# Cutting the last pair's second layer norm and quantising into pieces, and giving turns and products other banks

## The chip, the cores and the metric

The kernel runs on one NeuronCore of a Trainium2 chip. The metric is the device time of one execution in microseconds. The engines are PE (TensorE), DVE (VectorE), ACT (ScalarE), POOL (GpSimd) and SP, which only issues transfers. Each takes its instructions in the written order and waits on semaphores that the others raise.

## What is computed

The input x has 2048 rows of 128 float32. The reference is, cut to its core:

```
y = layernorm(x)
q, k, v = y @ Wq, y @ Wk, y @ Wv            # 16 heads of 64
a = softmax(q k^T / 8 + causal mask) v       # per head, 2048 x 2048
x = x + a @ Wo + bo
s = max(act_scale, 1e-5)
z = clip(round(layernorm(x) / s), -127, 127) * s
out = x + z @ (ternary_weight - 1)^T + bias  # 128 x 128
```

## The kernel before

The 16 heads are worked on as 8 pairs. A pair's queries are cut into four blocks of 512 rows. For each block the keys are walked in tiles of 128, up to the diagonal: 4, 8, 12 and 16 tiles for blocks 0 to 3, so a pair has 40 **units**. The main loop (`all_steps`) runs through **steps**: step s of a pair works on its unit s, and each engine has its own function `step` that says what it does there. For a unit PE makes the scores of both heads (L602, L605) into one of two banks `st`, ACT takes the exponential into one of five tiles `probs` (L727), POOL masks the diagonal tile (L1073), POOL and DVE add the tiles up into `acc` (POOL L1098; DVE L868 for one head, in blocks 2 and 3 and a few others), and PE multiplies them by v into the bank `o_ps` (L623, two units at every even step). "Items" are the products that only serve to find each row's largest logit: PE writes them into the two banks `max`, and DVE reduces them (L837). Items run 22 units ahead, so in the last pair the last of them is made at step 17, and the `max` banks aren't used after it.

Everything else is an **event** at a fixed step (tables `EVENTS` and, for the last pair, `LAST_EVENTS`), and all events go through one bank, `misc`: before an event PE waits until the event before it has left the bank (`event_gone`, `prev_event`). In the last pair these are, for each block: "sum" (PE adds the rows of `acc`, L539; then DVE turns, inverts, spreads and divides, L812 to L828, which ends with `o_scaled`), "out" (PE adds up the attention output of all pairs, 8 small products, L547 and L553; DVE adds it to x, L914, and measures mean and variance, L887 and L890), then ACT's square root (L716), DVE's second normalisation (`normalise_again`: four small instructions, then four of L337) and `quantise` (L930 to L942), "qturn" (PE transposes the quantised block, L565; ACT copies it, L711) and "prod" (PE multiplies by the ternary weights, L570; DVE adds the result, L804; SP writes the block out, L477). The events "out" are at steps 12, 18, 30 and 44, "sum" 3 at step 42, and after step 39 no unit is left. With "out" of block b at step s, the root comes at s + 2, the normalisation at s + 3 and the quantising at s + 4.

## Time and profile before

| | |
|---|---|
| median of 3 runs | 939.0 us (936.93 to 945.23) |
| profiled execution | 944.65 us, span of its trace 942.9 us |
| PE busy | 865.0 us, 92% of the span |
| DVE busy | 753.2 us, 80% |
| ACT, POOL busy | 413.1 and 498.6 us |
| stretch of the last pair that the change touches | from about 834 us to the end at 942.9 us |

Times in the trace count from the start of the span. A wait is read as the idle time of an engine ahead of an instruction, with the engine and line that released it. The granted clock of PE is 1.00 at 2.4 GHz and 0.50 at 1.2 GHz; a stretch between them holds both.

### The profile page before, as it was taken

To read this page: it belongs to the slowest core of one execution; us is meant where nothing else is said; L and a number is where in the kernel's file an instruction comes from. 1 tells how busy PE (TensorE), PEld (TensorE's weight loads), DVE (VectorE), ACT (ScalarE), POOL (GpSimd) and SP (SyncE) were. 2 spreads that over 40 slices of the span, in tenths; PEclk is the share of its full clock that TensorE was granted. 3 is DMA by queue.
4 is the path that set the end of the run, shared out by engine and by line. 5 is a ranking of instruction groups with operands and counts; after the bars stand their busy time and mean duration, and the time that the engine had idled before them with its cause. 6 is when DMAs were issued, how large, how long until landed. Compare 5 with 4: busy or idle time off the path is not lost.

```text
span 942.9 us, 13023 instructions
## 1 busy us (share of the span) xinstructions
PE 865.0 (92%) x3929; PEld 508.9 (54%) x3929; DVE 753.2 (80%) x1771; ACT 413.1 (44%) x605; POOL 498.6 (53%) x474
## 2 busy tenths in 40 slices
PE   4778999999999999999999999999999999978873
PEld 2444555555656555556565555556565555545432
DVE  7546889869887889879887888889887988779484
ACT  2522454345544543445543453455444444435241
POOL 5533645665466545665367446664466436645350
PEclk9968999999999999999999999999999999999886
DMA  3110211101100111110000120111000120100000
GB/s 92 34 22 2 48 23 56 24 21 23 34 6 18 47 29 52 23 37 17 23 13 12 48 79 2 23 43 30 6 16 23 23 79 1 23 12 1 23 0 22
DMA packets 27908, 26.27 MB, mean 28 GB/s; under 512 B 11200, under 2 KB 19136, under 8 KB 27328
## 3 DMA queue, kind: packets, MB, share of 16 engines
q1 hardware_dynamic: 27840, 25.46, 10.9%
q8 instruction: 31, 0.51, 0.2%
q14 instruction: 37, 0.30, 0.1%
HBM read 3.28 MB, written 1.05 MB: 5 GB/s over the span
## 4 chain that ended last, share of the span: by engine, by line
PE 64%; DVE 17%; issue 8%; ACT 4%; POOL 3%; POOLq 0%; DVEq 0%; ACTq 0%
PE o_ps L623 18%; PE max L586 13%; PE st L602 10%; PE st L605 10%; DVE part_max L837 5%; PE misc L560 3%; POOL acc L1098 2%; PE misc L539 2%; ACT probs L727 2%; PE misc L520 1%; DVE acc L864 1%; DVE ky_1a L789 1%; PE misc L507 1%; DVE recip L812 1%; DVE misc L820 1%
## 5 line engine op out<-in xcount | busy, mean ns | idle before, releaser
L1098 POOL TENSOR_TENSOR acc<-acc,probs 128x512 f32<-128x512 f32 (+5 forms) x256 | 339.7, 1327 | 218.2 <-ACT probs L727 203.0
L727 ACT ACTIVATE probs<-st 128x1024 f32<-128x1024 f32 (+1 forms) x320 | 280.8, 896 | 388.7 <-PE st L605 387.1
L837 DVE TENSOR_REDUCE part_max<-max 128x1 f32<-128x512 f32 x384 | 254.4, 683 | 51.0 <-PE max L586 47.0
L623 PE MATMUL o_ps<-probs,v 128*64 128x512 f32 (+3 forms) x1280 | 274.6, 548 | 2.2 <-POOL probs L1073 1.0
L868 DVE TENSOR_TENSOR acc<-acc,probs 128x512 f32<-128x512 f32 (+1 forms) x192 | 154.6, 805 | 5.0 <-ACT probs L727 3.2
L623 PEld LDWEIGHTS o_ps<-probs,v 128*64 128x64 f32 x1280 | 77.8, 137 | 131.2 <-issue 92.6
L1094 POOL TENSOR_TENSOR acc<-probs 128x512 f32<-128x512 f32 (+2 forms) x32 | 54.0, 1687 | 114.7 <-ACT probs L727 114.7
L1073 POOL TENSOR_SCALAR_AFFINE_SELECT probs<-probs 128x256 f32<-128x256 f32 x128 | 61.0, 477 | 65.7 <-ACT probs L727 63.7
L842 DVE TENSOR_REDUCE part_max<-max 128x1 f32<-128x256 f32 (+1 forms) x188 | 76.6, 407 | 16.7 <-PE max L586 16.3
L843 DVE CUSTOM_DVE_ANT_0 junk<-max,mask_qk 128x128 f32<-128x128 f32 x252 | 70.5, 280 | 7.7 <-PE max L586 6.7
L602 PE MATMUL st<-qx_1a,kx_1a 128*128 128x512 f32 (+2 forms) x160 | 61.5, 385 | 2.4 <-issue 2.4
L586 PE MATMUL max<-kx_0a,qx_0a 128*128 128x512 f32 (+2 forms) x158 | 56.6, 430 | 5.7 <-DVE part_max L837 3.4
L586 PE MATMUL max<-kx_0b,qx_0b 128*128 128x512 f32 (+2 forms) x158 | 55.5, 417 | 5.2 <-DVE part_max L837 3.9
L602 PE MATMUL st<-qx_0a,kx_0a 128*128 128x512 f32 (+2 forms) x160 | 59.9, 374 | 0.3 <-issue 0.3
L586 PE MATMUL max<-kx_1b,qx_1b 128*128 128x512 f32 (+2 forms) x160 | 52.3, 401 | 8.1 <-DVE part_max L837 7.8
L602 PE MATMUL st<-qx_1b,kx_1b 128*128 128x512 f32 (+2 forms) x160 | 59.2, 370 | 0.0
L602 PE MATMUL st<-qx_0b,kx_0b 128*128 128x512 f32 (+2 forms) x160 | 58.9, 368 | 0.0
L586 PE MATMUL max<-kx_1a,qx_1a 128*128 128x512 f32 (+2 forms) x160 | 54.5, 418 | 4.8 <-DVE part_max L837 4.2
L586 PEld LDWEIGHTS max<-kx_1b,qx_1b 128*128 128x128 f32 x160 | 27.6, 188 | 36.9 <-DVE part_max L837 21.3
L586 PEld LDWEIGHTS max<-kx_0b,qx_0b 128*128 128x128 f32 x158 | 28.4, 193 | 35.2 <-DVE part_max L837 24.2
L812 DVE STREAM_TRANSPOSE recip<-misc 128x512 f32<-128x512 f32 x32 | 22.8, 711 | 30.1 <-PE misc L540 30.1
L586 PEld LDWEIGHTS max<-kx_0a,qx_0a 128*128 128x128 f32 x158 | 28.5, 196 | 29.2 <-issue 12.2
(161 smaller groups left out, 1369.1 us busy)
## 6 DMA issues: line engine op xcount, KB each, us to landing
v<-xn SPq DMA_DIRECT2D x4, 1024.0 KB, 5.2
kx_0a<-kx_0a SPq DMA_DIRECT2D x16, 128.0 KB, 2.2
kx_0b<-kx_0b SPq DMA_DIRECT2D x16, 128.0 KB, 2.3
kx_1a<-kx_1a SPq DMA_DIRECT2D x16, 128.0 KB, 2.2
kx_1b<-kx_1b SPq DMA_DIRECT2D x16, 128.0 KB, 2.3
x_sb<-in_L_attn_x SPq DMA_DIRECT2D x4, 256.0 KB, 4.5
qy_0a<-qx_0a SPq DMA_DIRECT2D x8, 128.0 KB, 2.2
qy_0b<-qx_0b SPq DMA_DIRECT2D x8, 128.0 KB, 2.3
```

The costliest lines, as they stand in the source:

```text
L586: pe.matmul(to[:, 0:w], qx[pair.parity][h][:, BLOCK * b + P * r:BLOCK * b + P * (r + 1)], kx[pair.parity][h][:, BLOCK * ch:BLOCK * ch + w] ...
L602: pe.matmul(to[:, c0:BLOCK], kx[pair.parity][h][:, keys], qx[pair.parity][h][:, BLOCK * b + c0:BLOCK * (b + 1)], start=True, stop=False, s ...
L605: mm = pe.matmul(to[:, c0:BLOCK], ky[pair.parity][h][:, keys], qy[b % 2][h][:, c0:BLOCK], start=False, stop=True, skip_group_check=True)
L623: mm = pe.matmul(o_ps[HEAD * h:HEAD * (h + 1), c0:BLOCK], v_sb[pair.parity][:, j, HEAD * h:HEAD * (h + 1)], probs[u % RING][:, h, c0:BLOCK ...
L727: act.activation(probs[u % RING][:, :, c0:BLOCK], st_ps[u % 2][:, :, c0:BLOCK], ACT.Exp, scale=SCALE).then_inc(probs_done, 1)
L837: dve.tensor_reduce(part_max[:, b, row, ch:ch + 1], logits[:, :], AX.X, ALU.max).then_inc(max_taken, 1)
L842: dve.tensor_reduce(part_max[:, b, row, b:b + 1], logits[:, 0:P * r], AX.X, ALU.max)
L843: dve.tensor_tensor_reduce(out=junk[row % 2][:, :], in0=logits[:, P * r:P * (r + 1)], in1=mask_qk[:, :], scale=1.0, scalar=LOWEST, op0=ALU ...
L868: dve.tensor_tensor(to[:, c0:BLOCK], to[:, c0:BLOCK], probs[u % RING][:, B, c0:BLOCK], ALU.add).then_inc(acc_shared, 1)
L1073: pool.affine_select(out=tile, in_=tile, compare_op=ALU.is_ge, fill=0.0, base=0, pattern=[[0, 2], [1, P]], channel_multiplier=-1).then_inc ...
L1094: pool.tensor_tensor(to[:, :, c0:BLOCK], probs[(u - 1) % RING][:, heads, c0:BLOCK], probs[u % RING][:, heads, c0:BLOCK], ALU.add).then_inc ...
L1098: pool.tensor_tensor(to[:, :, c0:BLOCK], to[:, :, c0:BLOCK], probs[u % RING][:, heads, c0:BLOCK], ALU.add).then_inc(acc_pool, 1)
```

## The change

It touches the last pair alone. Turns ("qturn") are written into the first `max` bank and products ("prod") into the second, and the last "out" into `o_ps`; these no longer wait for `misc`. Each turn and product waits for its own bank's reader, and for all items to be taken. The turns are now at steps 27, 31, 39 and 49 (before 21, 25, 37, 49), the products at 28, 33, 43 and 50 (before 22, 27, 38, 50). In each "out" the four products with the identity come first, and then, behind the wait for `o_scaled`, the four with Wo. DVE's work on a block is cut into "measure", "normalise", "round" and "clip", each at a step of its own (`LAST_WORK`). The memset of `quant` moves from ahead of the normalisation into "clip". ACT takes one root for blocks 0 and 1 at step 21, and one each for block 2 (step 33) and block 3 (step 45).

```diff
@@ -96,2 +96,10 @@
-    21: ("qturn", 0, 0), 22: ("prod", 0, 0), 25: ("qturn", 0, 1), 27: ("prod", 0, 1), 37: ("qturn", 0, 2),
-    38: ("prod", 0, 2), 49: ("qturn", 0, 3), 50: ("prod", 0, 3),
+    27: ("qturn", 0, 0), 28: ("prod", 0, 0), 31: ("qturn", 0, 1), 33: ("prod", 0, 1), 39: ("qturn", 0, 2),
+    43: ("prod", 0, 2), 49: ("qturn", 0, 3), 50: ("prod", 0, 3),
+}
+LAST_ROOTS = {21: (0, 1), 33: (2,), 45: (3,)}
+LAST_WORK = {
+    18: ("measure", 0), 20: ("measure", 1), 23: ("normalise", 0), 24: ("normalise", 1), 25: ("round", 0),
+    26: ("clip", 0), 28: ("round", 1), 29: ("clip", 1), 32: ("measure", 2), 35: ("normalise", 2),
+    36: ("round", 2), 37: ("clip", 2), 45: ("measure", 3), 46: ("normalise", 3), 47: ("round", 3), 48: ("clip", 3),
@@ -369 +377 @@
-                if got:
+                if got and got[0][0] not in ("qturn", "prod"):
@@ -381,0 +390,6 @@
+        def last_bank(kind, arg):
+            if kind == "out":
+                return o_ps if arg == BLOCKS - 1 else misc
+            return max_ps[("qturn", "prod").index(kind)]
@@ -527 +541,7 @@
-                if before:
+                if kind in ("qturn", "prod"):
+                    pe.wait_ge(max_taken, PAIRS * ITEMS)
+                    wait(pe, drained[kind], arg or None)
+                    if kind == "prod":
+                        pe.wait_ge(drained["qturn"], arg + 1)
+                elif before and not (kind == "out" and pair.is_last and arg == BLOCKS - 1):
@@ -544,0 +565,3 @@
+                    to = last_bank(kind, arg)
+                    if arg == BLOCKS - 1:
+                        pe.wait_ge(o_copied, BLOCKS * PAIRS)
@@ -547,7 +570,8 @@
-                        pe.matmul(misc[:, at], yT[:, BLOCK * arg:BLOCK * (arg + 1)][:, at], ident[:, :],
-                                  start=True, stop=False, skip_group_check=True)
-                        if r == 0:
-                            pe.wait_ge(o_scaled, BLOCKS * (PAIRS - 1) + arg + 1)
-                            if arg == 0:
-                                wait(pe, wo_in[pair.parity], wo_loads(pair))
-                        mm = pe.matmul(misc[:, at], o_norm[:, at], wo_sb[pair.parity][:, :], start=False, stop=True,
+                        pe.matmul(to[:, at], yT[:, BLOCK * arg:BLOCK * (arg + 1)][:, at], ident[:, :],
+                                  start=(r == 0), stop=False, skip_group_check=True)
+                    pe.wait_ge(o_scaled, BLOCKS * (PAIRS - 1) + arg + 1)
+                    if arg == 0:
+                        wait(pe, wo_in[pair.parity], wo_loads(pair))
+                    for r in range(PER_BLOCK):
+                        at = slice(P * r, P * (r + 1))
+                        mm = pe.matmul(to[:, at], o_norm[:, at], wo_sb[pair.parity][:, :], start=False, stop=True,
@@ -565 +589 @@
-                        mm = pe.transpose(misc[:, P * r:P * (r + 1)], quant[:, P * r:P * (r + 1)], ident[:, :])
+                        mm = pe.transpose(last_bank(kind, arg)[:, P * r:P * (r + 1)], quant[:, P * r:P * (r + 1)], ident[:, :])
@@ -570 +594 @@
-                        mm = pe.matmul(misc[:, P * r:P * (r + 1)], quantT[:, P * r:P * (r + 1)], twT[:, :],
+                        mm = pe.matmul(last_bank(kind, arg)[:, P * r:P * (r + 1)], quantT[:, P * r:P * (r + 1)], twT[:, :],
@@ -711 +735,2 @@
-                    act.copy(quantT[:, :], misc[:, :]).then_inc(drained["qturn"], 1)
+                    wait(act, filled["prod"], arg or None)
+                    act.copy(quantT[:, :], last_bank(kind, arg)[:, :]).then_inc(drained["qturn"], 1)
@@ -772,3 +797,3 @@
-                    for kind, of, arg in events_at(pair, s - 2):
-                        if kind == "out" and of.is_last:
-                            take_root(slice(PER_BLOCK * arg, PER_BLOCK * (arg + 1)), 2 + arg + 1)
+                    if s in LAST_ROOTS:
+                        bs = LAST_ROOTS[s]
+                        take_root(slice(PER_BLOCK * bs[0], PER_BLOCK * (bs[-1] + 1)), 2 + bs[-1] + 1)
@@ -804 +829 @@
-                    dve.tensor_tensor(xn[:, ts, :], misc.rearrange("p (t d) -> p t d", d=DIM), x_sb[:, ts, :],
+                    dve.tensor_tensor(xn[:, ts, :], last_bank(kind, arg).rearrange("p (t d) -> p t d", d=DIM), x_sb[:, ts, :],
@@ -897 +921,0 @@
-                dve.wait_ge(var_done, n)
@@ -914 +938 @@
-                dve.tensor_tensor(x2, misc.rearrange("p (t d) -> p t d", d=DIM), x2, ALU.add
+                dve.tensor_tensor(x2, last_bank("out", b).rearrange("p (t d) -> p t d", d=DIM), x2, ALU.add
@@ -915,0 +940,2 @@
+            def measure_again(b):
@@ -917 +943 @@
-                measure(ts)
+                measure(block_tiles(b))
@@ -920,5 +946,5 @@
-                ts = block_tiles(b)
-                dve.wait_ge(filled["qturn"], b) if b else None
-                dve.memset(quant[:, :], 0.0)
-                invert_roots(ts, 2 + b + 1)
-                link(normalise(dve, ts))
+                roots = [bs for t, bs in sorted(LAST_ROOTS.items())]
+                for n, bs in enumerate(roots):
+                    if bs[0] == b:
+                        invert_roots(range(PER_BLOCK * b, PER_BLOCK * (bs[-1] + 1)), 2 + n + 1)
+                link(normalise(dve, block_tiles(b)))
@@ -926 +952 @@
-            def quantise(b):
+            def round_off(b):
@@ -933,0 +960,3 @@
+            def clip(b):
+                ts = block_tiles(b)
@@ -934,0 +964,2 @@
+                dve.wait_ge(filled["qturn"], b) if b else None
+                dve.memset(quant[:, :], 0.0)
@@ -1008,6 +1039,9 @@
-                    for kind, of, arg in events_at(pair, s - 3):
-                        if kind == "out" and of.is_last:
-                            normalise_again(arg)
-                    for kind, of, arg in events_at(pair, s - 4):
-                        if kind == "out" and of.is_last:
-                            quantise(arg)
+                    work, b = LAST_WORK.get(s, (None, None))
+                    if work == "measure":
+                        measure_again(b)
+                    elif work == "normalise":
+                        normalise_again(b)
+                    elif work == "round":
+                        round_off(b)
+                    elif work == "clip":
+                        clip(b)
```

PE in the last pair, around steps 24 to 26. `v` in these rows is the buffer in which the quantised block lies, `misc<-acc,ones` is "sum" 2. Before, from the scores of unit 25 on:

```order
L602 MATMUL st<-qx_1a,kx_1a 128x512 [waits probs_done]
L605 MATMUL st<-qy_1a,ky_1a 128x512
L602 MATMUL st<-qx_1b,kx_1b 128x512
L605 MATMUL st<-qy_1b,ky_1b 128x512
L565 MATMUL misc<-ident,v 128x128 [waits quant_done,drained_prod]
L565 MATMUL misc<-ident,v 128x128 x3
```

The turn of block 1 stands ahead of the scores of unit 26. Now, from "sum" 2 on:

```order
L559 MATMUL misc<-acc,ones 64x512 [waits acc_pool,acc_shared,drained_shift]
L560 MATMUL misc<-acc,ones 64x512
L626 MATMUL st<-qx_1a,kx_1a 128x512 [waits probs_done]
L629 MATMUL st<-qy_1a,ky_1a 128x512
L626 MATMUL st<-qx_1b,kx_1b 128x512
L629 MATMUL st<-qy_1b,ky_1b 128x512
L589 MATMUL max<-ident,v 128x128 [waits quant_done,max_taken]
L589 MATMUL max<-ident,v 128x128 x3
```

The first turn (block 0) is behind "sum" 2 and the scores of unit 27, and no transpose stands before them.

DVE around steps 15 and 16 of the last pair, before (L868 and L837 are the adding up and the items, L828 ends the division of "sum" 1):

```order
L828 TENSOR_TENSOR o_norm<-o_raw,misc 128x512 [waits filled_out,o_copied,spread_done]
L922 MEMSET v 128x512
L899 RECIPROCAL inv<-root 128x4 [waits root_done,var_done]
L900 SCALAR_TENSOR_TENSOR fix<-mean_var,inv 128x4 [waits chain]
L902 SCALAR_TENSOR_TENSOR fix<-fix,root 128x4 [waits chain]
L904 RECIPROCAL inv<-fix 128x4 [waits chain]
L337 TENSOR_SCALAR xn<-x_sb,mean_var,inv 128x128 [waits chain]
L337 TENSOR_SCALAR xn<-x_sb,mean_var,inv 128x128 x3
L837 TENSOR_REDUCE part_max<-max 128x1 [waits max_made,chain]
L837 TENSOR_REDUCE part_max<-max 128x1 [waits max_made]
L868 TENSOR_TENSOR acc<-acc,probs 128x512 [waits acc_shared,probs_done]
L930 TENSOR_SCALAR xn<-xn,columns 128x512
```

Normalisation and quantising of block 0 stand between the items of steps 15, 16 and 17. Now the same place of the items has none of them, and the work on block 0 begins at step 23:

```order
L893 TENSOR_TENSOR acc<-acc,probs 128x256 [waits acc_shared,diagonal_done]
L923 RECIPROCAL inv<-root 128x8 [waits root_done]
L924 SCALAR_TENSOR_TENSOR fix<-mean_var,inv 128x8 [waits chain]
L926 SCALAR_TENSOR_TENSOR fix<-fix,root 128x8 [waits chain]
L928 RECIPROCAL inv<-fix 128x8 [waits chain]
L345 TENSOR_SCALAR xn<-x_sb,mean_var,inv 128x128 [waits chain]
L345 TENSOR_SCALAR xn<-x_sb,mean_var,inv 128x128 x3
L893 TENSOR_TENSOR acc<-acc,probs 128x128 [waits acc_shared,diagonal_done,chain]
L345 TENSOR_SCALAR xn<-x_sb,mean_var,inv 128x128 x4
L956 TENSOR_SCALAR xn<-xn,columns 128x512 [waits chain]
L958 TENSOR_SCALAR v<-xn,columns 128x512 [waits chain]
L959 TENSOR_SCALAR v<-xn 128x512
L889 TENSOR_TENSOR acc<-probs 128x512 [waits filled_sum,probs_done,chain]
```

Blocks 0 and 1 are normalised one behind the other (L345 is the line that was L337), behind the adding up of unit 22, and round 0 (L956 to L959) is split from clip 0.

PE at the end of the last pair, now:

```order
L589 MATMUL max<-ident,v 128x128 [waits quant_done,drained_qturn,max_taken]
L589 MATMUL max<-ident,v 128x128 x3
L647 MATMUL o_ps<-probs,v 64x256 [waits diagonal_done]
L647 MATMUL o_ps<-probs,v 64x256
L647 MATMUL o_ps<-probs,v 64x128 [waits diagonal_done]
L647 MATMUL o_ps<-probs,v 64x128
L559 MATMUL misc<-acc,ones 64x512 [waits acc_pool,acc_shared,drained_out]
L560 MATMUL misc<-acc,ones 64x512
L594 MATMUL max<-twT,v 128x128 [waits drained_qturn,twt_done,drained_prod,max_taken]
L594 MATMUL max<-twT,v 128x128 x3
L570 MATMUL o_ps<-ident,yT 128x128 [waits o_copied,drained_out]
L570 MATMUL o_ps<-ident,yT 128x128 x3
L577 MATMUL o_ps<-wo,o_norm 128x128 [waits o_scaled]
```

The turn of block 2 stands ahead of the last values, its product behind "sum" 3, and the identity products of the last "out" ahead of the wait for `o_scaled`. Before, turn and product of block 2 stood in steps 37 and 38, and all of the last "out" waited for `o_scaled`.

## Rows read from the trace of the kernel before

**Rows 1.** The page, parts 1 and 2: busy us and share; granted clock in slices.

```profile
PE 865.0 (92%) x3929; PEld 508.9 (54%) x3929; DVE 753.2 (80%) x1771; ACT 413.1 (44%) x605; POOL 498.6 (53%) x474
...
PEclk9968999999999999999999999999999999999886
```

**Rows 2.** PE's waits, 825 to 943 us: us in total, times, longest.

```profile
PE misc L565 <- DVE v L939: 12.9, 2, 8.3
PE misc L565 <- DVE xn L804: 3.7, 1, 3.7
PE max L586 <- DVE part_max L837: 3.7, 2, 3.1
PE misc L547 <- DVE o_norm L828: 2.6, 1, 2.6
PE misc L570 <- DVE o_norm L828: 1.9, 1, 1.9
...
PE o_ps L623 <- POOL probs L1073: 1.0, 2, 0.6
PE misc L535 <- DVE x_sb L914: 0.8, 1, 0.8
```

**Rows 3.** Windows: stretch, its us, each engine's busy us, granted PE clock, DMA.

```profile
core 0: us, PE busy (x) PEld busy (x) DVE busy (x) ACT busy (x) POOL busy (x), PEclk, DMA share, GB/s
...
848.00:852.00 4.00, 3.91 (x9) 2.85 (x10) 3.86 (x9) 1.01 (x1) 0.00 (x0) 0.59 0.00 0
...
870.00:873.60 3.60, 0.00 (x0) 0.00 (x0) 3.53 (x5) 0.94 (x1) 1.26 (x1) 0.87 0.00 0
873.60:880.60 7.00, 7.00 (x20) 3.06 (x21) 1.17 (x3) 1.61 (x2) 1.26 (x1) 0.58 0.13 37
880.60:884.00 3.40, 1.49 (x8) 0.96 (x7) 2.86 (x5) 1.02 (x1) 1.07 (x1) 1.00 0.00 0
...
911.00:917.40 6.40, 6.40 (x24) 3.76 (x25) 3.11 (x5) 1.19 (x2) 1.31 (x2) 0.53 0.00 0
```

**Rows 4.** The chain of waits, 800 to 943 us: start, us, what.

```profile
876.42 3.39 PE o_ps L623 x8
879.81 0.43 PE misc L539
...
885.80 1.87 PE o_ps L623 x8
...
889.02 0.23 PE st L605
...
936.99 2.09 PE misc L570 x8
```

**Rows 5.** Timeline of ACT: start, us, instruction, idle before.

```profile
860.35 1.28 ACT L716 ACT_TABLE_LOAD   x1
861.64 0.30 ACT L716 ACTIVATE root<-mean_var,columns 128x4 f32<-128x4 f32 x1
861.96 1.28 ACT L727 ACT_TABLE_LOAD   x1
863.25 0.81 ACT L727 ACTIVATE probs<-st 128x768 f32<-128x768 f32 x1
...
864.42 0.62 ACT L727 ACTIVATE probs<-st 128x512 f32<-128x512 f32 x1
```

**Rows 6.** Timeline of DVE, third block's second normalisation and quantising.

```profile
899.62 0.48 DVE L922 MEMSET v<- 128x512 f32 x1
...
900.78 2.81 DVE L337 TENSOR_SCALAR xn<-x_sb,mean_var,inv 128x128 f32<-128x128 f32 x4
903.63 0.69 DVE L868 TENSOR_TENSOR acc<-acc,probs 128x512 f32<-128x512 f32 x1
904.24 1.50 DVE L930 TENSOR_SCALAR xn<-xn,columns 128x512 f32<-128x512 f32 x1
...
910.12 0.73 DVE L939 COPY_PREDICATED v<-v 128x512 f32<-128x512 int32 x1
```

**Rows 7.** Timeline of POOL in the same stretch.

```profile
903.80 1.65 POOL L1098 TENSOR_TENSOR acc<-acc,probs 128x512 f32<-128x512 f32 x1 [0.55 <-ACT probs L727]
```

**Rows 8.** Timeline of DVE, last block: division, attention added, memset, quantising.

```profile
922.72 0.69 DVE L828 TENSOR_TENSOR o_norm<-o_raw,misc 128x512 f32<-128x512 f32 x1
926.98 0.69 DVE L914 TENSOR_TENSOR x_sb<-misc,x_sb 128x512 f32<-128x512 f32 x1 [3.57 <-PE misc L553]
...
929.05 0.48 DVE L922 MEMSET v<- 128x512 f32 x1
...
930.24 1.11 DVE L337 TENSOR_SCALAR xn<-x_sb,mean_var,inv 128x128 f32<-128x128 f32 x4
931.39 0.49 DVE L930 TENSOR_SCALAR xn<-xn,columns 128x512 f32<-128x512 f32 x1
...
934.36 0.73 DVE L939 COPY_PREDICATED v<-v 128x512 f32<-128x512 int32 x1
```

## The prediction

> **What bounds the kernel now.** The page first: PE is busy for 92% of the span, at full clock in all but the first and last slices [rows 1]. The change touches the last pair alone, so the question is what PE waits for there. The view of PE's waits from 825 us on answers it [rows 2]. Without the tail (the longest wait of the first row, 8.3 us, and 2.6 us for the last division) PE waits 12.9 - 8.3 = 4.6, 3.7, 3.7, 1.9, 1.0 and 0.8 us, 15.7 us together. Nearly all of it is released by DVE, and most at an instruction of the second normalisation, the quantising, or the item behind them. The windows [rows 3] show a second cost: when PE comes back from a wait of 3.1 us or more, its granted clock is near 0.5 for a while, and the same values take 3.39 us in place of 1.87 [rows 4], a factor of 1.81. After the wait of 1.9 us the clock stayed at 1.00 in the window from 880.60 [rows 3].
>
> **What the change takes away, up to the end of "sum" 3.** All six waits: DVE's normalisation no longer stands ahead of the items of steps 16 and 17, turns and products don't wait for `misc`, and "sum" 2 isn't behind a product. 15.7 us. The slow clock behind three of them: a clock of 0.59 over 4.0 us is 3.3 us at the low level, 0.58 over 7.0 us is 5.9, and 0.53 over 6.4 us is 6.0 [rows 3]. PE is busy in all three. Work at the low level costs 1 - 1/1.81 = 0.45 of its time, so 1.5 + 2.6 + 2.7 = 6.8 us. Product 2 moves behind "sum" 3: at full clock 2.09/1.81 = 1.1 us [rows 4]. The other turns and products stay inside the stretch. Sum: 23.6 us.
>
> **What it adds there.** PE's prices at full clock: scores of a full unit 4 x 0.23 = 0.93 us, values of two full units 1.87, a "sum" two pairs of 0.43 = 0.86 [rows 4]; narrower units in proportion.
>
> (1) The root at step 21. ACT takes exponential 21 (0.81 us), a table load, the root and a load (1.28 + 0.30 + 1.28 = 2.9), then exponential 22 (0.62), 4.3 us in all [rows 5]. PE has 2.6 us of work in that time (scores 22 and 23, values 20 and 21) and needs exponential 22 for scores 24: a wait of 1.7 us. The Trainium skill (ScalarE: Activation LUTs, "What ACT_TABLE_LOAD costs") puts a switch of table at about 2.66 us, the load of 1283 ns and a drain of 1380 ns. Here the trace has the load at 1.28 us and the next instruction 0.01 to 0.03 us behind it; by the page's figure this wait would be 2.8 us longer, and I go by the rows.
>
> (2) Turn 0 at step 27. DVE starts normalising once unit 22 is masked and added, 0.6 us after PE begins scores 24. Between there and the end of clip 0 it has one whole block, the normalisation of block 1 and two adds. A whole block took 6.0 us from memset to last write in the undisturbed tail (929.05 to 935.09) [rows 8], and 11.2 us beside POOL's sums, one add of 0.69 included (899.62 to 910.85) [rows 6], where one instruction of 0.49 took 1.50. A normalisation is 1.1 to 2.8 us [rows 6, 8]. So 8.1 to 14.3 us. POOL has no sum in unit 24, and half of the stretch is free of it, so I take 10.0. PE meanwhile has scores 24 to 27 (3.7), values 22 to 25 (2.6) and "sum" 2 (0.9), 7.1 us. The wait is 0.6 + 10.0 - 7.1 = 3.5 us, with ends of 1.6 and 7.8. Behind PE's turn are the scores of unit 28, and on ACT exponential 28 behind the copy: both are in this price. The clock behind it: 1.5 to 2.7 us by the three windows, nothing by the wait of 1.9 us; I take 2.0.
>
> (3) Turn 1 at step 31, products 0 and 1: DVE is free of "sum" 2 about 5 us after clip 0, then has round 1, product 0, an add and clip 1, and PE comes to turn 1 some 13 us after turn 0. That is level; I take nothing, and put it in the range.
>
> (4) The root at step 33 and the last masks: the same counting leaves PE 0.3 and 0.6 us short, 0.9 us.
>
> (5) Turn 2 at step 39. From exponential 34 on, DVE has a block with POOL running all the time, 11.2 us with one add, and one to two adds more: 12.0 us. PE has scores 36 to 39, values 34 to 37 and the wait of (4): 6.7 us. The wait is 5.3 us, ends 1.4 (undisturbed) and 5.9. Clock behind it: turn, values 38 and 39 and "sum" 3 are 2.0 us of work, at the low level 1.6 more.
>
> Sum: 1.7 + 3.5 + 2.0 + 0.9 + 5.3 + 1.6 = 15.0 us.
>
> **The tail.** Before, 3.57 us lay between the last division and the add of the attention [rows 8], eight products on PE at the low clock. Now the four identity products and product 2 (2.0 us at full clock, 3.8 at the low) fill the 2.6 us in which PE waited for the division [rows 2], and four products are left: 0.9 us at full clock, 1.8 at the low, 3.0 if PE comes late too. I take 1.8: a gain of 1.8. The memset no longer runs while ACT takes the last root, and stands in clip 3 instead: 0.4 us lost [rows 8]. The rest of the tail keeps its order. The two table loads and the root that fall away on ACT, and the 1.3 us "measure" of block 0 that moves, cost PE nothing beyond the waits already counted. Transfers keep their number and size; the three early ones leave some microseconds later and end far ahead of the last.
>
> **Sum.** 23.6 - 15.0 + 1.8 - 0.4 = 10.0 us less. The profiled execution took 944.65 us, so it would take 934.6; it is one of the slower ones, and against the median of 939.0 us the same 10.0 us give **929.0 us**.
>
> **The rivals.**
> A. DVE comes early. If POOL's sums hardly touch it, turn 0 waits 1.6 us and the clock stays up (3.9 us more), and turn 2 waits less by up to 3.9 and its clock cost of 1.6. Gain 14 to 19 us: 920 to 925. For it: a wait of 1.9 us left the clock alone. Against: the contended block [rows 6] lay in the same units.
> B. DVE comes late: every piece at its price beside POOL. Turn 0 waits up to 7.8 us, with 2.7 for the clock, and the tail keeps 3.0: gain 10.0 - 4.3 - 0.7 - 1.2 = 4 us, or 7 with half of it: 932 to 935. For it: blocks 0 and 1 now lie back to back in a stretch with block 3's sums.
> C. POOL takes over. Its sum takes 1.65 us beside DVE [rows 7], PE's unit 1.87. If DVE's pieces hold POOL so that a unit takes 2.4 us in the 16 units of block 3, 16 x 0.55 = 8.8 us go: 938. Against: in the last trace POOL waits for ACT ahead of most sums [rows 7].
> D. Slower: the clock doesn't come back between turn 0 and turn 2. Some 30 us of PE work lie there; at the low level they take 24 us more, of which 2 are counted. Then 10.0 - 22 = -12, 951 us; if DVE then catches up and turn 2 costs nothing (6.9 us back), 944. It decides once some 12 us of full-speed work more than I count run at the low level (12 x 0.81 = 10). Against: all three windows come back to 1.00 within 7 us.
>
> **Chances and range.** Forecast 0.42 (926 to 932), A 0.22, B 0.21, C 0.09, D 0.06. The range of 921 to 936 leaves out D, C and the ends of A. A measurement of this kernel tells about 1% (9.4 us, below 929.6) from no change. Faster by more: A and two thirds of the forecast's own range, 0.50. Within 1%: the other third, B, C and part of D, 0.47. Slower: 0.03.
>
> **What would show it.** Right: no wait of PE between the items of step 16 and "out" 1, and a granted clock of 1.00 there; a wait of 1 to 2 us ahead of scores 24, released by ACT; waits on "round" and "clip" only at turns 0 and 2, of 2 to 6 us, each with a dip of the clock; no idle time ahead of "sum" 2; under 3 us between the last division and the last add of attention. Wrong: a wait of over 3 us at turn 1 or a product (then (3) is mis-sized), idle time of POOL gone in block 3 (C), or a clock of 0.5 for more than 7 us at a time (D).

## The result, and the profile after

The change takes the median from 940.16 to 928.68 us; the ratio to the kernel before, timed beside it, is 0.9874 (95% interval 0.9837 to 0.9912), 8 to 15 us. Run again later the medians are 940.68 and 927.62 us and the ratio 0.9856 (0.9835 to 0.9877). The forecast was 929.0 us. One execution of the kernel before (1208 us) and one of the steps alone below (1655.5 us) were disturbed, far longer than all the others, and are left out of ratios and of the medians given here.

The page of the changed kernel, parts 1 and 2 (the columns are those of [rows 1]):

```profile
PE 855.2 (93%) x3929; PEld 503.7 (55%) x3929; DVE 754.5 (82%) x1767; ACT 410.5 (44%) x602; POOL 497.7 (54%) x474
...
PEclk9999999999999999999999999999999999999996
```

The span is 923.3 us against 942.9. Not all of the 19.6 us are the change's. The wait for the row of shifts ahead of the scores of unit 12 of the last pair (released by "issue" in both) marks a point in front of everything that changes. It is at 829.36 us before and at 822.21 us now. What is compared below is therefore the **last stretch**, from those scores to the end: 942.9 - 829.36 = 113.5 us before, 923.3 - 822.21 = 101.1 us now.

PE's waits in the changed kernel, 815 to 924 us (us in total, times, longest), to be held against [rows 2]:

```profile
PE max L589 <- DVE v L970: 17.0, 4, 8.7
PE st L626 <- ACT probs L752: 1.9, 2, 1.6
...
PE max L594 <- ACT v L736: 0.9, 1, 0.9
PE misc L555 <- DVE x_sb L938: 0.8, 1, 0.8
```

The waits at `max` for items and those for `misc` (3.7, 3.7 and 1.9 us) are gone. Of the 17.0 us ahead of turns 8.7 are the last turn's, which waited 8.3 before; the timeline of PE has the others (start, us, then the idle time and what ended it in brackets):

```profile
853.37 0.67 PE L626 MATMUL st<-qx_1a,kx_1a 128*128 128x512 f32 x1 [1.60 <-ACT probs L752]
...
864.42 0.63 PE L589 MATMUL max<-ident,v 128*128 128x128 f32 x4 [1.67 <-DVE v L970]
...
876.51 0.63 PE L589 MATMUL max<-ident,v 128*128 128x128 f32 x4 [0.96 <-DVE v L970]
...
898.72 1.09 PE L589 MATMUL max<-ident,v 128*128 128x128 f32 x4 [5.70 <-DVE v L970]
```

These are the waits for exponential 22 ahead of scores 24, and those at turns 0, 1 and 2. The windows of the changed kernel, as in [rows 3], show the clock behind three of them:

```profile
core 0: us, PE busy (x) PEld busy (x) DVE busy (x) ACT busy (x) POOL busy (x), PEclk, DMA share, GB/s
853.40:856.80 3.40, 3.40 (x13) 1.85 (x13) 2.89 (x11) 1.12 (x2) 2.08 (x4) 0.51 0.00 0
864.40:868.00 3.60, 3.58 (x18) 1.77 (x19) 3.50 (x5) 1.61 (x2) 1.87 (x2) 1.00 0.00 0
898.70:905.30 6.60, 6.58 (x30) 4.28 (x31) 3.88 (x8) 2.45 (x3) 0.00 (x0) 0.55 0.00 0
```

The clock was at its low level behind the first wait (1.60 us) and the last (5.70 us), and up behind turn 0. The timeline of DVE, with the adding up of unit 25 beside POOL, the normalisation of block 2 and the tail, answers to [rows 6, 8]:

```profile
859.29 1.68 DVE L889 TENSOR_TENSOR acc<-probs 128x512 f32<-128x512 f32 x1
...
888.40 3.11 DVE L345 TENSOR_SCALAR xn<-x_sb,mean_var,inv 128x128 f32<-128x128 f32 x4
...
904.84 0.69 DVE L853 TENSOR_TENSOR o_norm<-o_raw,misc 128x512 f32<-128x512 f32 x1
...
906.78 0.69 DVE L938 TENSOR_TENSOR x_sb<-o_ps,x_sb 128x512 f32<-128x512 f32 x1 [0.65 <-PE o_ps L577]
...
909.15 0.18 DVE L923 RECIPROCAL inv<-root 128x4 f32<-128x4 f32 x1 [0.36 <-ACT root L741]
```

From the end of the last division (904.84 + 0.69 = 905.53) to the add of attention (906.78) there are now 1.25 us, before 3.57. The last row waits 0.36 us for ACT's root, which the memset used to hide.

### The profile page after: what moved, and what is told of

It is laid out like the page before. It is cut to its first block, busy times and chain, and to the rows that moved or that the text cites. A ratio compares the mean times of both kernels' runs of the same rounds, so it can differ in the third digit from the quotient of the medians.

```text
span 923.3 us, 13016 instructions
## 1 busy us (share of the span) xinstructions
PE 855.2 (93%) x3929; PEld 503.7 (55%) x3929; DVE 754.5 (82%) x1767; ACT 410.5 (44%) x602; POOL 497.7 (54%) x474
## 4 chain that ended last, share of the span: by engine, by line
PE 66%; DVE 19%; issue 7%; ACT 5%; POOL 2%; DMA 0%; DVEq 0%; ACTq 0%; POOLq 0%
PE o_ps L647 18%; PE max L610 13%; PE st L626 11%; PE st L629 11%; DVE part_max L862 5%; PE misc L584 3%; ACT probs L752 2%; PE misc L559 2%; DVE acc L893 1%; POOL acc L1132 1%; DVE acc L889 1%; PE misc L534 1%; PE misc L521 1%; DVE ky_1a L814 1%; DVE junk L868 1%
## 5 line engine op out<-in xcount | busy, mean ns | idle before, releaser
L647 PE MATMUL o_ps<-probs,v 128*64 128x512 f32 (+3 forms) x1280 | 271.5, 544 | 0.1
L893 DVE TENSOR_TENSOR acc<-acc,probs 128x512 f32<-128x512 f32 (+1 forms) x192 | 160.7, 837 | 5.4 <-POOL probs L1107 3.6
L868 DVE CUSTOM_DVE_ANT_0 junk<-max,mask_qk 128x128 f32<-128x128 f32 x252 | 70.5, 280 | 5.9 <-PE max L610 4.9
L610 PEld LDWEIGHTS max<-kx_1a,qx_1a 128*128 128x128 f32 x160 | 28.2, 188 | 29.0 <-DVE part_max L862 14.6
```

The costliest lines, as they stand in the source:

```text
L610: pe.matmul(to[:, 0:w], qx[pair.parity][h][:, BLOCK * b + P * r:BLOCK * b + P * (r + 1)], kx[pair.parity][h][:, BLOCK * ch:BLOCK * ch + w] ...
L647: mm = pe.matmul(o_ps[HEAD * h:HEAD * (h + 1), c0:BLOCK], v_sb[pair.parity][:, j, HEAD * h:HEAD * (h + 1)], probs[u % RING][:, h, c0:BLOCK ...
L868: dve.tensor_tensor_reduce(out=junk[row % 2][:, :], in0=logits[:, P * r:P * (r + 1)], in1=mask_qk[:, :], scale=1.0, scalar=LOWEST, op0=ALU ...
L893: dve.tensor_tensor(to[:, c0:BLOCK], to[:, c0:BLOCK], probs[u % RING][:, B, c0:BLOCK], ALU.add).then_inc(acc_shared, 1)
```

## The experiments

All start from the changed kernel, but for the kernel before, run again. "Stretch" is always the last stretch, read in the trace of the run, one trace for each. "The repeat" is the changed kernel run once more; its stretch is 102.6 us. The diffs show the entries and lines that matter and not the whole edit; `...` marks what is left out.

### The banks alone, and the steps alone

Banks alone: the old steps and four roots, with `measure_again(arg)` right behind `add_attention(arg)`.

```diff
-    27: ("qturn", 0, 0), 28: ("prod", 0, 0), 31: ("qturn", 0, 1), 33: ("prod", 0, 1), 39: ("qturn", 0, 2),
-    43: ("prod", 0, 2), 49: ("qturn", 0, 3), 50: ("prod", 0, 3),
+    21: ("qturn", 0, 0), 22: ("prod", 0, 0), 25: ("qturn", 0, 1), 27: ("prod", 0, 1), 37: ("qturn", 0, 2),
+    38: ("prod", 0, 2), 49: ("qturn", 0, 3), 50: ("prod", 0, 3),
...
-LAST_ROOTS = {21: (0, 1), 33: (2,), 45: (3,)}
+LAST_ROOTS = {14: (0,), 20: (1,), 32: (2,), 46: (3,)}
...
-    18: ("measure", 0), 20: ("measure", 1), 23: ("normalise", 0), 24: ("normalise", 1), 25: ("round", 0),
-    26: ("clip", 0), 28: ("round", 1), 29: ("clip", 1), 32: ("measure", 2), 35: ("normalise", 2),
-    36: ("round", 2), 37: ("clip", 2), 45: ("measure", 3), 46: ("normalise", 3), 47: ("round", 3), 48: ("clip", 3),
+    15: ("normalise", 0), 16: ("quantise", 0), 21: ("normalise", 1), 22: ("quantise", 1),
+    33: ("normalise", 2), 34: ("quantise", 2), 47: ("normalise", 3), 48: ("quantise", 3),
```

> The changed kernel with its banks (turns and products in the max banks, the last out in o_ps, identity products first), but with the old steps: measured, normalised and quantised where the kernel before does it, turns and products at 21 to 50 as before, four roots. Compared is the stretch from the scores of unit 12 of the last pair to the end: 113.5 us in the trace of before, 101.1 us in that of the change. Theory (the gain is mostly DVE's work taken from ahead of the items and shifted to where PE has work of its own; the banks alone give the waits at misc back in part): the wait of about 3 us ahead of the items of step 17 stays, the wait for product 1 (1.9 us) is gone, the wait at turn 1 shrinks from 3.7 to 1 to 2 us, that at turn 2 stays at 4 to 5 us, tail 1.7 us shorter: stretch 105 to 108 us. Rival (the banks are the whole change): 101 to 103 us.

Measured: stretch 104.7 us, median 932.9 us, ratio 0.9923 (0.9896 to 0.9949). PE's timeline:

```profile
840.26 1.39 PE L607 MATMUL max<-kx_1b,qx_1b 128*128 128x512 f32 x2 [2.59 <-DVE part_max L860]
...
851.78 0.27 PE L552 MATMUL misc<-ident,row_max 128*8 128x128 f32 x1 [2.38 <-DVE x_sb L936]
...
864.83 0.63 PE L586 MATMUL max<-ident,v 128*128 128x128 f32 x4 [1.10 <-DVE v L968]
...
897.42 1.09 PE L586 MATMUL max<-ident,v 128*128 128x128 f32 x4 [4.80 <-DVE v L968]
...
909.22 1.16 PE L574 MATMUL o_ps<-wo,o_norm 128*128 128x128 f32 x8 [1.49 <-DVE o_norm L851]
```

The wait at the items of step 17 is still there (2.59 us), the one ahead of "shift" grew to 2.38 us, turn 1 waits 1.10 us in place of 3.7, product 1 no longer waits. The last row is the last "out", whose four products with Wo wait 1.49 us for the last division, behind the identity products. The mechanism is the one of the theory, the gain somewhat larger than expected (105 to 108 us).

Steps alone:

```diff
-            return max_ps[("qturn", "prod").index(kind)]
+            return misc
...
-                if got and got[0][0] not in ("qturn", "prod"):
+                if got:
...
-                    pe.wait_ge(max_taken, PAIRS * ITEMS)
-                    wait(pe, drained[kind], arg or None)
+                    event_gone(pe, *before)
+                    if kind == "qturn":
+                        wait(pe, drained["prod"], arg or None)
```

> The changed kernel with turns and products back in misc, behind the event before them; all steps, the three roots and the last out in o_ps as in the change. Theory (turn 0 now waits until sum 2 has left misc, which DVE gets to only after clip 0): the wait at turn 0 grows from 1.7 to 6 or 7 us, the clock falls behind it (2 to 3 us more), turn 2 about as in the change: stretch 106 to 110 us against 101.1. Rival (the steps are the whole change and the bank costs nothing): 101 to 102 us.

Measured: stretch 112.8 us, median 939.1 us, ratio 0.9994 (0.997 to 1.0019): nothing is left of the gain. PE's timeline, turn 0 and product 2:

```profile
868.42 1.12 PE L589 MATMUL misc<-ident,v 128*128 128x128 f32 x4 [7.70 <-DVE o_norm L853]
...
912.45 2.08 PE L594 MATMUL misc<-twT,v 128*128 128x128 f32 x8 [2.59 <-DVE o_norm L853]
```

Turn 0 waits 7.70 us for the division of "sum" 2, as expected (6 to 7). Two waits were missed, and the stretch lies 3 us above the expected range: turn 1 waits 1.42 us for "out" 1 to leave `misc`, and product 2 waits 2.59 us for the division of "sum" 3 and runs at the low clock ahead of the last "out", so that 5.6 us pass from the end of the division to the add of attention, against 1.2 in the repeat. So neither half is the change. The banks alone give 8 to 9 us of the stretch, the steps alone under 1, both together 10 to 12.5: the new steps put turn 0 close behind "sum" 2 and product 2 right behind "sum" 3, where only a bank of their own makes them cheap.

### Four roots again

```diff
-LAST_ROOTS = {21: (0, 1), 33: (2,), 45: (3,)}
+LAST_ROOTS = {21: (0,), 23: (1,), 33: (2,), 45: (3,)}
```

> The changed kernel with a root of its own for block 0 (step 21) and block 1 (step 23): one root and two table loads more on ACT, DVE with four small instructions more. Theory (a root costs what PE lacks in work beside 2.9 us of ACT): exponential 24 comes 2.9 us later, PE waits about 1 us more ahead of scores 26, DVE's four small instructions 0.7 us later at turn 0: stretch 102 to 103.5 us against 101.1. Rival (ACT has room, four roots cost nothing): 101 us. Rival (each switch costs its full 2.9 us): 104 us or more.

Measured: stretch 103.8 us, median 928.9 us. A wait for ACT of 0.8 us ahead of scores 26 is new, as in the theory. Against the repeat of the changed kernel below, whose clock did the same, the fourth root costs 1.2 us, 0.8 of them this wait. It is one trace against one, and the whole times don't tell the two kernels apart.

### The changed kernel and the kernel before once more

> The changed kernel once more, for the spread of its last stretch. In its first trace the clock was low from the scores of unit 24 on and PE came late to turn 0 (wait 1.7 us); in the kernel with the last out in misc, the same up to step 43, it stayed up there and turn 0 waited 4.3 us. Theory (which of the two happens is a matter of when the granted clock falls beside the wait of 1.6 us ahead of scores 24, and changes from execution to execution): stretch from scores 12 to the end 101 or 103.3 us, and nothing between. Rival (the kernel with the last out in misc is slower there for a reason of its own): 101 us again.

Measured: stretch 102.6 us, median 927.6 us: between the two values expected, nearer the second. PE's timeline and the windows (a second fence) of this run:

```profile
854.37 0.47 PE L626 MATMUL st<-qx_1a,kx_1a 128*128 128x512 f32 x1 [1.60 <-ACT probs L752]
...
866.77 0.63 PE L589 MATMUL max<-ident,v 128*128 128x128 f32 x4 [4.27 <-DVE v L970]
...
901.55 1.09 PE L589 MATMUL max<-ident,v 128*128 128x128 f32 x4 [5.70 <-DVE v L970]
```

```profile
854.40:857.80 3.40, 3.34 (x17) 2.06 (x18) 2.88 (x11) 1.74 (x4) 2.10 (x4) 1.00 0.00 0
866.80:870.30 3.50, 3.50 (x12) 1.82 (x14) 3.40 (x7) 1.61 (x2) 0.21 (x1) 0.60 0.00 0
870.30:873.00 2.70, 2.70 (x16) 1.48 (x13) 2.67 (x4) 0.00 (x0) 1.59 (x1) 0.89 0.00 0
901.50:908.00 6.50, 5.91 (x32) 3.77 (x32) 4.11 (x9) 2.46 (x3) 0.00 (x0) 0.73 0.00 0
```

The wait ahead of scores 24 is 1.60 us again, but the granted clock stayed at 1.00 behind it, where it was 0.51 in the first trace. PE then came to turn 0 earlier and waited 4.27 us in place of 1.67, and the clock fell behind that wait (0.60). Of eight traces with the root at step 21 only the first has the low clock ahead of turn 0; the kernels with four roots, with the last out in `misc`, with block 2 earlier and with clip 2 late also waited 4.1 to 4.3 us at turn 0.

And yet the first trace, with the slower PE, reached turn 0 sooner: 864.42 - 822.21 = 42.2 us into the stretch, against 866.77 - 823.19 = 43.6. DVE tells why. Its timeline in the first trace, with POOL's row below it, and then the same of the repeat:

```profile
857.91 0.49 DVE L956 TENSOR_SCALAR xn<-xn,columns 128x512 f32<-128x512 f32 x1
858.43 0.49 DVE L958 TENSOR_SCALAR v<-xn,columns 128x512 f32<-128x512 f32 x1
```

```profile
859.13 1.28 POOL L1128 TENSOR_TENSOR acc<-probs 128x512 f32<-128x512 f32 x1 [3.48 <-ACT probs L752]
```

```profile
858.92 1.53 DVE L956 TENSOR_SCALAR xn<-xn,columns 128x512 f32<-128x512 f32 x1
860.48 1.37 DVE L958 TENSOR_SCALAR v<-xn,columns 128x512 f32<-128x512 f32 x1
```

```profile
858.88 1.28 POOL L1128 TENSOR_TENSOR acc<-probs 128x512 f32<-128x512 f32 x1 [2.22 <-ACT probs L752]
```

Round 0 begins 4.54 us behind the start of scores 24 in the first trace and 4.55 in the repeat. POOL's sum of units 24 and 25 needs exponential 25; it begins 5.76 us behind the same point in the first trace, where slow scores made that exponential late, and 4.51 in the repeat. So in the repeat it began 0.04 us ahead of round 0, and two instructions of 0.49 us took 1.53 and 1.37; in the first trace round 0 was nearly through when POOL began (857.91 to 859.26). There POOL's sums fell on the adding up and on one instruction of clip 0 instead, and over the whole of DVE's work up to turn 0 the first trace is 1.35 us shorter. The Trainium skill (SBUF — State Buffer, "Who interferes with whom") says that VectorE in its two-port modes, which a tensor_scalar can enter, contends with GpSimd for a pair of ports, and that whichever issues first holds it for its whole instruction; the two traces agree, with 1.53 against 0.49 us. The two traces of the changed kernel differ by 1.5 us of stretch; differences below that are compared only between runs whose clock did the same at scores 24.

> The kernel before once more. Its first trace has 829.4 us ahead of the scores of unit 12 of the last pair, the changed one 822.2 us, though the order up to there is the same. Theory (chance of the start: the clock of the first 100 us): 820 to 830 us ahead of it, and the stretch behind it 113.5 us give or take 1. Rival (the change moves something earlier): 829 us again.

Measured: the scores of unit 12 start at 826.1 us, stretch 112.6 us, both as the theory has it. The first trace of before had 829.4 and 113.5 us; turn 1 waited 3.73 us there and 2.62 here. The windows of the first trace of before, and below them those of the repeat of the changed kernel, at the start of the program (stretch, us, busy us of PE, weight loads, DVE, ACT and POOL, granted clock, DMA):

```profile
48.00:72.00 24.00, 19.56 (x57) 12.22 (x58) 11.15 (x32) 6.37 (x13) 7.91 (x9) 0.61 0.10 22
72.00:96.00 24.00, 21.02 (x77) 10.95 (x77) 16.16 (x41) 6.79 (x12) 8.90 (x7) 0.89 0.01 2
```

```profile
48.00:72.00 24.00, 18.89 (x72) 10.86 (x73) 13.60 (x38) 8.53 (x17) 8.32 (x9) 0.93 0.10 22
72.00:96.00 24.00, 21.34 (x91) 11.62 (x92) 18.51 (x44) 7.47 (x13) 14.82 (x11) 1.00 0.01 2
```

In fourteen traces with the same order up to there, the scores of unit 12 start between 821.5 and 829.4 us. The three latest starts (829.4, 829.1, 827.9) all have 0.61 and 0.89 in these windows; the trace that started at 823.2 has 0.93 and 1.00. Most of the difference is there early: ACT's first copy into `o_raw` starts between 67.9 and 73.2 us in the fourteen traces, its fifth between 180.0 and 186.8. The 7 us that the two first spans differ by beyond the last stretch are such a start, not the change's.

### The last out back in misc

```diff
-                return o_ps if arg == BLOCKS - 1 else misc
+                return misc
...
-                elif before and not (kind == "out" and pair.is_last and arg == BLOCKS - 1):
+                elif before:
...
-                    if arg == BLOCKS - 1:
-                        pe.wait_ge(o_copied, BLOCKS * PAIRS)
```

> The changed kernel with the last out in misc behind the last division, so that its four identity products stand behind the division too. Theory (they are the tail's gain): 0.9 to 1.7 us more between the last division and the add of the attention, stretch 102 to 103 us against 101.1. Rival (the tail's gain comes from product 2 keeping PE's clock up, not from the identity products): under 0.5 us more.

Measured: stretch 103.8 us, 1.2 more than the repeat. The timeline of DVE in this kernel, and below it in the repeat of the changed one:

```profile
907.00 0.69 DVE L851 TENSOR_TENSOR o_norm<-o_raw,misc 128x512 f32<-128x512 f32 x1
...
909.84 0.69 DVE L936 TENSOR_TENSOR x_sb<-misc,x_sb 128x512 f32<-128x512 f32 x1 [1.54 <-PE misc L575]
```

```profile
907.34 0.69 DVE L853 TENSOR_TENSOR o_norm<-o_raw,misc 128x512 f32<-128x512 f32 x1
...
909.27 0.69 DVE L938 TENSOR_TENSOR x_sb<-o_ps,x_sb 128x512 f32<-128x512 f32 x1 [0.65 <-PE o_ps L577]
```

From the division's end to the add 909.84 - 907.69 = 2.15 us against 909.27 - 908.03 = 1.24: the identity products are 0.9 us of the tail, the lower end of the theory. The rest of the tail's gain (3.57 to 2.15) is PE's clock: all eight products stand behind the division here, as before the change, but take 2.1 us in place of 3.5, since they run at the high level. The rival thus had a part of it: 1.4 us are the clock's. But it need not be product 2 that keeps the clock up. With the banks alone product 2 stands ahead of "sum" 3, the identity products alone stand in the wait, and the add comes 910.42 - 909.17 = 1.25 us behind the division all the same. What the two kernels share is a wait of 1.5 us just ahead of the last products in place of 2.6.

### Block 2 a step earlier, and the common root later

```diff
-    35: ("normalise", 2), 36: ("round", 2), 37: ("clip", 2),
+    34: ("normalise", 2), 35: ("round", 2), 36: ("clip", 2),
```

> The changed kernel with normalise, round and clip of block 2 a step earlier (34, 35, 36). Theory (turn 2 waits 5.7 us because DVE begins block 2 only behind the add of unit 34, which waits for exponential 34 behind the last root but one): DVE begins about 1.5 to 2 us earlier, turn 2 waits 4 us, stretch 1 to 1.5 us shorter than the changed kernel's in the same state of the clock (99.5 to 102). Rival (POOL's and DVE's sums only change places, and PE then waits for a sum): no change or a new wait ahead of a scores or values.

Measured: stretch 102.2 us, 0.5 less than the repeat (1 to 1.5 were expected), median 927.9 us. PE's timeline at turn 2, and the window behind it:

```profile
904.90 1.09 PE L587 MATMUL max<-ident,v 128*128 128x128 f32 x4 [3.81 <-DVE v L968]
```

```profile
904.90:912.00 7.10, 6.73 (x32) 3.84 (x32) 4.54 (x9) 2.45 (x3) 0.00 (x0) 0.63 0.00 0
```

The wait shrank by 1.9 us, as the theory has it, and turn 2 started 1.3 us earlier; but a clock of 0.63 over the 7.1 us behind it (0.73 over 6.5 us in the repeat) gave most of it back. Worked out as in the prediction, that is 5.3 us at the low level against 3.5, or 0.8 us more.

```diff
-    27: ("qturn", 0, 0), 28: ("prod", 0, 0), 31: ("qturn", 0, 1), 33: ("prod", 0, 1), 39: ("qturn", 0, 2),
+    29: ("qturn", 0, 0), 31: ("prod", 0, 0), 33: ("qturn", 0, 1), 34: ("prod", 0, 1), 39: ("qturn", 0, 2),
...
-LAST_ROOTS = {21: (0, 1), 33: (2,), 45: (3,)}
+LAST_ROOTS = {24: (0, 1), 33: (2,), 45: (3,)}
...
-    23: ("normalise", 0), 24: ("normalise", 1), 25: ("round", 0), 26: ("clip", 0), 28: ("round", 1), 29: ("clip", 1),
+    25: ("normalise", 0), 26: ("normalise", 1), 27: ("round", 0), 28: ("clip", 0), 29: ("round", 1), 30: ("clip", 1),
```

> The changed kernel with the common root of blocks 0 and 1 at step 24 in place of 21, and their work and turns two to four steps later (normalise 25 and 26, round and clip 27 and 28, then 29 and 30; turns 29 and 33, products 31 and 34). Theory (the 1.6 us ahead of scores 24 come from the 2.9 us of ACT beside narrow units; between full units PE has 3.7 us of its own): that wait goes, the clock stays up, turn 0 waits 2 to 5 us still as DVE begins later; stretch 99 to 103 us. Rival (the work only moves on and meets block 2's): turn 1 and turn 2 wait longer, 103 to 106 us.

Measured: stretch 105.3 us, median 931.9 us. PE's timeline:

```profile
853.29 0.47 PE L624 MATMUL st<-qx_1a,kx_1a 128*128 128x512 f32 x1 [0.57 <-issue]
...
859.97 1.08 PE L645 MATMUL o_ps<-probs,v 128*64 128x512 f32 x4 [1.26 <-ACT probs L750]
...
873.00 1.09 PE L587 MATMUL max<-ident,v 128*128 128x128 f32 x4 [6.03 <-DVE v L968]
```

The wait ahead of scores 24 fell to 0.57 us, but 1.26 us came up at the values of unit 25, and turn 0 waits 6.03 us, since DVE begins later. The theory's mechanism holds for scores 24 alone; the rival's time was right, by a wait at turn 0 and not at turns 1 and 2.

### Three attempts at the remaining waits

Clip 2 behind the last adds:

```diff
-    39: ("qturn", 0, 2), 43: ("prod", 0, 2),
+    43: ("qturn", 0, 2), 48: ("prod", 0, 2),
...
-    35: ("normalise", 2), 36: ("round", 2), 37: ("clip", 2),
+    34: ("normalise", 2), 35: ("round", 2), 41: ("clip", 2),
```

> The changed kernel with block 2 normalised and rounded a step earlier (34, 35), but clipped at step 41, behind DVE's last adds; turn 2 behind sum 3 (step 43) and product 2 at step 48, so that its add falls where DVE waits for product 3. Stretches from scores 12 to the end so far: changed kernel 101.1 and 102.6 us, block 2 a step earlier alone 102.2. Theory (the wait of 5.7 us at turn 2 holds back the last values and sum 3, and with them DVE, which then waits 2.4 us for sum 3): values and sum 3 run at full clock, clip 2 lies beside sum 3, DVE turns sum 3 about 2.3 us earlier: stretch 99 to 100.5 us. Rival (DVE is the bound from unit 34 on, the order changes nothing): 102 us. Rival (product 2 next to product 3 delays it): tail 1 to 2 us longer, 103 us.

Measured: stretch 100.6 us, 2.1 less than the repeat; median 927.1 us. DVE's timeline, and the window of PE's clock:

```profile
902.14 0.72 DVE L835 STREAM_TRANSPOSE recip<-misc 128x512 f32<-128x512 f32 x1
...
903.94 0.69 DVE L851 TENSOR_TENSOR o_norm<-o_raw,misc 128x512 f32<-128x512 f32 x1
906.79 0.69 DVE L936 TENSOR_TENSOR x_sb<-o_ps,x_sb 128x512 f32<-128x512 f32 x1 [2.17 <-PE o_ps L575]
```

```profile
901.60:906.80 5.20, 4.91 (x22) 4.65 (x23) 2.90 (x6) 1.87 (x2) 0.00 (x0) 0.50 0.00 0
```

The stretch is at the upper end of what was expected (99 to 100.5). DVE turns "sum" 3 at 902.14 - 822.65 = 79.5 us of the stretch, 2.9 us earlier than in the repeat (905.54 - 823.19). From the division's end to the add it is 2.16 us instead of 1.24, since turn 2 and all of the last out now run at 0.50. Product 2 beside product 3 delayed nothing: turn 3 starts 8.66 us behind the add of attention here and 8.65 in the repeat. The block is normalised and rounded at the same steps as in the last section's first kernel (102.2 us); what differs is the place of clip, turn and product, and that is 1.6 us of stretch, in one trace each.

The common root a step earlier:

```diff
-LAST_ROOTS = {21: (0, 1), 33: (2,), 45: (3,)}
+LAST_ROOTS = {20: (0, 1), 33: (2,), 45: (3,)}
...
-    20: ("measure", 1),
+    19: ("measure", 1),
```

> The changed kernel with block 1 measured at step 19 in place of 20 and the common root at 20 in place of 21. Theory (the root delays exponential 22, for which DVE's normalisation waits behind the add of unit 22; before exponential 21 it costs PE about 1.2 us at the values of unit 21 and nothing at scores 24): DVE begins about 1.5 us earlier, turn 0 waits 1.5 us less than 4.3: stretch 1 to 1.5 us shorter than 102.6. Rival (the wait only moves from scores 24 to the values of unit 21): 102 to 103 us.

Measured: stretch 102.1 us, median 927.8 us. PE's timeline:

```profile
852.70 0.87 PE L645 MATMUL o_ps<-probs,v 128*64 128x384 f32 x4 [1.09 <-POOL probs L1105]
...
866.53 0.63 PE L587 MATMUL max<-ident,v 128*128 128x128 f32 x4 [4.27 <-DVE v L968]
```

It is the rival: the wait ahead of scores 24 is gone and 1.09 us stand at the values of unit 21; turn 0 waits 4.27 us as before, and comes 0.5 us earlier (866.53 - 823.48 = 43.1).

Both, and the memset of block 3 behind its measuring:

> Both of the last two together, and the memset for block 3 right behind its measuring, where DVE waits 0.4 us for the last root. Theory: the three gains add up, 2.5 + 1.3 + 0.4 = 4 us: stretch 98 to 99 us against 102.6. Rival (the gains at turn 0 are given back at turn 1 or by the clock): 100 us or more.

Measured: stretch 100.0 us, 2.6 less than the repeat, median 926.0 us, ratio 0.9858 (0.9831 to 0.9884). The shortest stretch of all that compute the reference, but by its interval not told apart from the changed kernel in whole times. Expected were 98 to 99 us. Beyond the kernel with clip 2 late the gain is 0.6 us. At turn 0 this kernel is 0.6 us ahead of that one, counted from the scores of unit 12 (866.95 - 823.90 = 43.05 against 866.27 - 822.65 = 43.62), but at turn 2 only 0.14 (78.89 against 79.03): the root's gain is mostly given back on the way, as the rival has it. The other 0.4 us are the memset's, in the tail, as expected.

The limit of it, a kernel that leaves out the quantising of three blocks and so doesn't compute the reference:

> The changed kernel without the arithmetic of round and clip for blocks 0, 1 and 2 (seven instructions a block are left out with the bias add; the memset of quant stays and releases the turn). Theory (all waits at turns 0 to 2 are DVE's quantising): no wait of over 0.5 us at turns 0 and 1, one of 1 to 2 us or none at turn 2, clock up; stretch 101 - 1.7 - 1.0 - 5.7 - 2 for the clock = 91 to 94 us. Rival (POOL's sums pace PE in block 3): waits for POOL in their place, 96 us or more.

Measured: stretch 91.0 us. PE's timeline at turn 2, the only turn of the three that still waits:

```profile
897.22 0.63 PE L589 MATMUL max<-ident,v 128*128 128x128 f32 x4 [1.53 <-DVE v L968]
```

Against the repeat, DVE's round and clip for blocks 0 to 2 still cost 102.6 - 91.0 = 11.6 us of the stretch in the changed kernel, the low clock behind their waits included (one trace each). POOL doesn't pace PE: no wait for it appears in their place.

## Why the prediction was right, and where not

**The waits taken away** were right in the main. The waits for items and for `misc` went, with the low clock behind them: from the scores of unit 12 to those behind "out" 1 it was 26.7 us (829.36 to 856.09) and is 20.7 (822.21 to 842.94), 6.0 less. One of the six terms was counted as gone without a reason: the 0.8 us ahead of "shift" stand in the trace of after as before (0.8). They are the wait for DVE's add of the attention, which the change doesn't touch.

**The root at step 21**: 1.7 us forecast, 1.59 or 1.60 measured in every run that has it there. By an estimate from the Trainium skill's figure for a switch (ScalarE: Activation LUTs, "What ACT_TABLE_LOAD costs") it would have been some 4.5 us; the traces don't bear that out. What the step lacked is the clock behind this wait: at the low level in one trace (0.51), up in the other. I had taken it from one place that a wait of 1.9 us leaves the clock alone, and the window quoted for it ends 0.3 us behind that wait; what shows it are the values at 885.80, which took 1.87 us [rows 4]. One such place doesn't make it the rule.

**Turn 0**: 3.5 us forecast, 1.67 or 4.27 measured. From the start of scores 24 to that of turn 0 I had 10.6 us for DVE and 7.1 for PE. In the repeat they are 866.77 - 854.37 = 12.4 and 12.4 - 4.27 = 8.1, in the first trace 11.05 and 9.4. DVE's term was too small by 1.8 and 0.5 us, PE's by 1.0 and 2.3, and in the difference the errors cancel in part, which is luck. What decides DVE's share is where POOL's sums fall on its work, which I had only bounded (8.1 to 14.3).

**Turn 1**: nothing forecast, 0.96 us in the first trace, none in the repeat. **The root at step 33 and the masks**: 0.9 forecast, 0.26 measured; no wait for a mask appeared. **Turn 2**: 5.3 forecast, 5.70 measured, with the clock down behind it. Taking the block at its price beside POOL was right: the normalisation took 3.11 us (2.81 in [rows 6]).

**The tail**: 1.8 us forecast between division and add, 1.25 measured. The memset: 0.4 us lost as forecast, 0.36 of it as a wait for ACT's root.

**The sum**: 10.0 us forecast. The stretches give 113.5 - 101.1 = 12.5 us (unrounded) for the first pair of traces and 112.6 - 102.6 = 10.0 for the second, the medians 11.5 and 13.1. What the change adds was forecast at 15.0 us. In the repeat it is 1.60 + 4.27 + 1.5 + 0.24 + 5.70 + 1.6 = 14.9, with the clock behind turns 0 and 2 worked out from the windows as in the prediction (3.4 and 3.5 us at the low level, times 0.45). The terms on both sides were about right; what was mis-sized is small (0.8 too much for "shift", 0.7 too much for masks, 0.8 too little for the wait at turn 0 in the repeat, 0.6 too little for the tail), and the clock near turn 0 decides the rest. That the forecast of 929.0 us came within 0.3 and 1.4 us of the two medians (928.7 and 927.6) is partly luck: two traces of the changed kernel differ by 1.5 us in their stretches alone, two of the kernel before by 1.0.

Of the signs named ahead, the repeat shows all. The first trace misses three: turn 0 waited under 2 us, the clock stayed up behind it, and turn 1 waited too.

Of the rivals, B and C fell: the wait at turn 0 was at most 4.3 us in the changed kernel, not 7.8 (6.03 where the work was put two steps later), and POOL ends none of PE's waits in its two traces. D did not occur: ahead of the tail the clock was back at full within 7 us each time. Of A the first trace shows one half, a wait of 1.67 us at turn 0 and the clock up behind it, but for another reason: the clock's cost was paid ahead of turn 0, PE came late, and POOL's sum missed round 0. The other half, a short wait at turn 2, did not come (5.70 us in both).

Rival A's argument, that a short wait leaves the clock alone, holds in seven of the eight traces with the wait of 1.60 us and not in the eighth. What sets that one apart stays open. The Trainium skill (TensorE: Matmul & The Clock Gate, "What's actually happening") says of the rise at a kernel's start that its point varies from run to run of the same kernel; here it is the fall that varies.

## What to carry to other kernels

Before a side job is moved to other steps, look which buffer it shares with the work it is moved next to: the new steps without their own banks gave nothing (0.9994), the banks without the steps most of the gain, both more than the sum of the two (10 to 12.5 us of stretch against 8 to 9 and under 1). When one engine's side job is the last thing that another waits for, ask what stands behind that wait in order: turn 2 held back values and a sum that didn't need it, and placing it behind them shortened the stretch by 1.6 us more than starting it earlier did. In the whole times (927.1 and 927.9 us) that isn't seen.

## What was not expected of the hardware

The same order of instructions lost its clock behind the same 1.60 us of idle PE in one execution and kept it in another, and the wait at turn 0 changed by 2.6 us. DVE's price beside POOL changed with it: 0.49 or 1.53 us for the same instruction, as POOL's sum began 1.2 us behind it or 0.04 us ahead of it. And the way to the same instruction, the scores of unit 12, took 821.5 to 829.4 us from run to run, with most of the difference there by 190 us, and with the granted clock in two early windows between 0.61 and 0.93, and 0.89 and 1.00. Much of the spread of this kernel's times comes from its start, so two spans should not be compared without a mark inside them.
